# The table of turns of an eight-core transformer kernel, reordered for all five engines

**Profiler page.** How to read it: one execution, slowest core, us unless ns; L and a number is a source line. 1 busy time by engine, 2 the same in 40 slices (tenths; PEclk the granted TensorE clock), 3 DMA queues, 4 the chain that set the end, 5 groups by cost and what they waited for, 6 DMA issues and landing times.

```text
span 436.4 us, 7879 instructions; the slowest of 8 cores (430.9 to 436.4 us)
## 1 busy us (share of the span) xinstructions
PE 379.0 (87%) x2433; PEld 247.0 (57%) x2433; DVE 335.0 (77%) x1135; ACT 291.5 (67%) x787; POOL 163.5 (37%) x220
## 2 busy tenths in 40 slices
PE   2889899899999989999989879978868999988666
PEld 2656667546645656567745656755634555545344
DVE  3697544698699647888699557779999579887994
ACT  1116989777998998979886998843332548885122
POOL 5001346378559625576167445624033000000000
PEclk9998999999999999999999999999978579999679
DMA  6990000000000000000000002242315500000001
GB/s 160 249 268 19 2 0 3 0 3 0 2 1 2 2 0 2 0 2 2 0 2 0 2 2 89 54 94 65 88 31 141 121 3 5 1 3 2 1 0 48
DMA packets 15452, 15.99 MB, mean 37 GB/s; under 512 B 2110, under 2 KB 13096, under 8 KB 15400
## 3 DMA queue, kind: packets, MB, share of 16 engines
q1 hardware_dynamic: 15412, 15.50, 13.6%
HBM read 13.30 MB, written 2.10 MB: 35 GB/s over the span
## 4 chain that ended last, share of the span: by engine, by line
PE 42%; DVE 26%; ACT 18%; DMA 5%; issue 4%; POOL 2%; SPq 1%; DVEq 0%; POOLq 0%; ACTq 0%
ACT back L1106 9%; PE banks L888 6%; PE banks L894 6%; PE banks L901 5%; PE banks L871 4%; DVE neg_c L1223 4%; PE banks L820 4%; PE banks L839 3%; PE banks L803 3%; ACT front L1118 3%; PE banks L783 3%; PE banks L989 3%; DMA front<-bounce_k 2%; DVE back L1257 2%; PE banks L857 2%
## 5 line engine op out<-in xcount | busy, mean ns | idle before, releaser
L763 POOL TENSOR_TENSOR back<-back,rz 128x256 f32<-128x256 f32 x96 | 70.6, 758 | 74.3 <-DVE rz L1272 74.1
L1118 ACT ACTIVATE front<-banks 128x512 f32<-128x512 f32 (+3 forms) x116 | 70.8, 642 | 34.5 <-PE banks L894 22.3
L1118 ACT ACTIVATE back<-banks 128x512 f32<-128x512 f32 (+1 forms) x120 | 57.1, 495 | 42.6 <-PE banks L803 21.7
L1257 DVE CUSTOM_DVE_ANT_0 back<-banks,masks 128x128 f32<-128x128 f32 x192 | 52.5, 331 | 21.4 <-PE banks L839 21.2
L717 POOL TENSOR_TENSOR rstd<-rstd,minus_half 128x2 f32<-128x2 f32 x24 | 16.8, 699 | 135.5 <-DVE rstd L1330 135.4
L1106 ACT ACTIVATE back<-back,bias,qk_rn 128x128 f32<-128x128 f32 (+1 forms) x128 | 64.9, 512 | 0.4 <-DVE bias L1266 0.3
L894 PE MATMUL banks<-wqkv_b,shifted 128*128 128x512 f32 x96 | 50.1, 616 | 2.5 <-DVEq L1397 1.6
L1223 DVE TENSOR_REDUCE neg_c<-banks 128x2 f32<-128x512 f32 x64 | 42.1, 685 | 11.7 <-PE banks L783 11.1
L723 POOL TENSOR_TENSOR back<-back 128x512 f32<-128x512 f32 x32 | 40.5, 1274 | 12.5 <-DVE back L1393 12.2
L839 PE MATMUL banks<-front 64*128 64x128 f32 (+2 forms) x384 | 40.4, 333 | 4.8 <-DVE negmax L1257 2.3
L871 PE MATMUL banks<-front 128*64 128x128 f32 (+2 forms) x384 | 37.1, 319 | 2.0 <-ACT front L1118 1.6
(11 more groups left out here) (153 smaller groups left out, 781.5 us busy)
## 6 DMA issues: line engine op xcount, KB each, us to landing
front<-bounce_q SPq DMA_DIRECT2D x8, 288.0 KB
front<-bounce_k SPq DMA_DIRECT2D x24, 96.0 KB
wqkv_b<-in_wqkv_b SPq DMA_DIRECT2D x2, 768.0 KB
early<-in_wqkv_a SPq DMA_DIRECT2D x3, 256.0 KB, 6.6
bounce_q<-back SPq DMA_DIRECT2D x12, 64.0 KB, 1.8
bounce_k<-back SPq DMA_DIRECT2D x12, 64.0 KB
w<-in_w SPq DMA_DIRECT2D x2, 341.0 KB
normed<-in_x SPq DMA_DIRECT2D x4, 128.0 KB, 3.9
```

Of the source, the lines that this page charges most:

```text
L763: last = g.tensor_tensor(weights, weights, rz[L][:, two, t:t + 1].broadcast_to([P, 2, cols.stop - cols.start]), ALU.mult)
L1118: f(dst, src, func).then_inc(sem_taken(L, name), 1)
L1257: last = v.tensor_tensor_reduce(pair_probs[L][:, b, mine], ps(L, name)[:, cols_of(core, t)], masks[:, 0 if core == "A" else 1, mine], -1.0 ...
```

**Timings so far.**

- median of 3 runs: 437.85 us (437.31 to 463.75)
- profiled execution, its own time: 438.2 us
- span of its slowest core: 436.4 us
- spans of the 8 cores: 430.9 to 436.4 us
- TensorE matmul busy: 379.0 us, 87%
- VectorE busy: 335.0 us, 77%
- ScalarE busy: 291.5 us, 67%
- GpSimd busy: 163.5 us, 37%

**Task.**

```python
def _L0_ffn_ref(x, ...):                     # part B
    for l in range(DEPTH):
        x = _layer(x, wqkv[l], q_scale[l], k_scale[l], wo[l], ln_g[l], ln_b[l], w1[l], b1[l], w2[l], b2[l])
    return x
...
def _L1_ffn_ref(x, w_gate, w_up, w_down):    # part D
    gate = fp4_linear(x, w_gate)
    y = fp4_linear(x, w_up)
    h = jax.nn.silu(gate) * y
    return fp4_linear(h, w_down)
...
h = _layernorm(x, axis=-1) * (1 + ca) + sa
x = x + ga * _L0_attn_ref(h, L0_attn_Wqkv, L0_attn_Wo)       # part A
h = _layernorm(x, axis=-1) * (1 + cb) + sb
x = x + gb * _L0_ffn_ref(h, ...)                             # part B
...
h = _layernorm(x, axis=-1) * (1 + ca) + sa
x = x + ga * _L1_attn_ref(h, L1_attn_W_q, L1_attn_W_k, L1_attn_W_v, L1_attn_W_o)   # part C
h = _layernorm(x, axis=-1) * (1 + cb) + sb
x = x + gb * _L1_ffn_ref(h, L1_ffn_w_gate, L1_ffn_w_up, L1_ffn_w_down)             # part D
return x
```

**Patch.** All five strings of turns are replaced. The number of steps of each lane, their order within a lane, the instructions and the waits remain; what differs is how the lanes' steps follow each other on each engine. The diff is cut to the beginning and the end of the strings of TensorE and VectorE; those of SyncE, GpSimd and ScalarE change in the same way.

```diff
 TURNS = {
...
     "tensor": (
-        "b a c b a2 s c2 b c b a c a b s a2 c s c2 s a c2 b a b a b a c b2 a c s a s a c s a c d c a d3 b d2 s a b c "
-        "d b s d c a c a b a d s d c b d a c d2 b c a b d a c s2 b d c a c d a c b c a d c3 s c a s b a c2 d a2 s a "
...
-        "a3 d b c b a d a b d a b3 d b2 a3 d a b d b c a d b2 a b2 d b a b d3 a b a d b d b a d2 b2 d b d b2 d3 b2 "
-        "d2 b d3 b d4 b d a d a d b d b d2 b a b d2 a d b d "
+        "s c a b c s a c s b c s b a2 c b2 a2 c a2 c2 s c2 b s a c a b s a b a s b2 c a s a c a c d3 c a d2 b a b c "
+        "d b d2 s c a c a b d a b c s d2 c a s3 c b d a b a d c d c b a d c a d c a b c a c d s c2 s3 a d c a2 c b d "
...
+        "b d a b3 a b a d a d b a b2 d a b a2 b c a d b2 d3 a d a b d3 b d b2 d b d a d a b2 a d b d2 b d3 b4 d b a "
+        "d4 b d2 a d b2 d b2 a d2 b d2 b a d2 "
     ),
...
     "vector": (
-        "a c a b a c d c a3 c a c d c b c b a c b2 c b2 c s4 a s a s3 b a s3 c s2 c s a s b s a s4 c a b c a d c d s "
...
-        "c2 d b c d b d c3 a2 c b2 c d a3 d a3 d a b d b a c b d3 a d b2 d b2 a b d b2 a b d b d2 b a b d b a d b d "
-        "b d b d2 a2 b d2 a d3 a d a d2 b d b2 c b3 a d2 b2 d a b d b a b d9 b d a2 b d b d "
+        "b a d c a2 c2 a c d a c2 a2 b c b a b3 c3 s b a s4 a s2 c2 s b s a s a2 s3 c s3 a s5 b c d a d c a c d b2 a "
...
+        "d c a c d c d b d c b c a b a c d b2 a2 d a d a d a d2 a2 d b3 d b a2 b2 c d b2 d a b a b d b d a b d2 a b2 "
+        "d b a d b d2 a d b d a d3 a d a d2 a b2 d c b4 d2 a2 b2 d b d b d b d b d2 b d b d3 b a d a b d3 "
     ),
 }
```

**Predicted.** TensorE, busy for 379.0 of 436.4 us, was taken to bound most of the kernel. From 437.85 us, 1 + 2.4 + 0.5 us less gave about 434; the forecast was 434.5 us, range 427 to 442 us.

**Effect.** Run time went down by 0.75%.

| | before | after |
|---|---|---|
| time, median of 14 runs of each | 437.9 us | 434.79 us |
| ratio to before, 95% interval | 1 | 0.9925 [0.9904, 0.9947] |
| TensorE matmul busy, slowest core | 379.0 us | 375.2 us |
| spans of the 8 cores, profiled execution | 430.9 to 436.4 us | 427.8 to 432.8 us |

What follows compares the result with a forecast made beforehand.

Steps and rivals of the forecast that it cites:

- the end: Last 36 us, hanging on VectorE's quantisation steps; lanes b, d and a still end close together; gain of 1 us.
- the middle: 280 to 345 us: moving single steps around two transfers of keys may return a fifth of 11.8 us idle, about 2.4 us.
- the filled 250 us: 30 to 280 us, filled to 93% by four interleaved lanes: exchanges of one wait for another, gain of 0.5 us or so.
- the start: First 7.4 us wait for an input load; TensorE's first product is for lane c in both tables; nothing gained.
- TensorE's 379.0 us of busy time stay: Whole kernel: no instruction added or removed, so TensorE's busy time stays; only its 57 us of idle time can move.
- The way to the other side: 30 to 280 us: engines stand before ready work, 18.1 us lost grows by half; about 447 us, slower by 2%; chance 0.07.

**Why the prediction came true in its number and not in its places.**

Each core takes four lanes (its batch entries a to d) through parts A, B, C and D, and the table of turns sets in which order each engine serves them; a lead, below, is by how much earlier than in the kernel before a mark is reached, on the mean of the eight cores.

The time was forecast as 434.5 us with a range of 427 to 442 us, and measured as 434.79 us. The direction, the size and the forecast that no change over 2% was likely are right. The sum was 1 us at the end (from 400 us on), 2.4 us in the middle (280 to 345 us) and 0.5 us in the filled 250 us (30 to 280 us), with nothing at the start; that is 3.9 us, or 434.0 us, and the forecast stood half a microsecond above its own sum. That the number came out is luck as far as the places go, for the terms missed:

- **The start, "nothing is gained there": wrong, and the largest missing term.** The wait of 7.4 us for the first input is indeed unmoved. But TensorE was idle for 11.9 us in the first 30 us, so 4.5 us lay behind that wait, and I wrote them off with it. They were waits for VectorE to normalise inputs and to empty banks of q and k between its quantisation steps, and one of 0.8 us for ScalarE; their order is what the table sets. With the new turns for the first 45 us alone, TensorE passed from its first product to the modulation products in 22.6 us where it had needed 24.7 us (means of the eight cores), the lead was 2.2 us when the last lane left part A at 111 us and still 2.2 us when the first lane split its keys at 272 us, and the kernel was faster, ratio 0.9946 [0.9909, 0.9984].
- **The middle, 2.4 us from moving steps around the two transfers of keys: not there.** With the new turns from 290 us on and the old ones before, the ratio was 0.9985 [0.9957, 1.0012], which leaves room for 1.9 us at most where this term and the next make 3.4 us. In the kernel after, two transfers of keys stayed on the chain of work, with 5.64 and 4.11 us where they had 6.00 and 4.80 us.
- **The end, 1 us: not seen.** The same run has the middle and the end together; a gain of 1 us at the end alone lies within its interval and is not excluded.
- **The filled 250 us, 0.5 us: right in kind, undersized.** With the new turns up to 130 us the lead grew by 1.1 us between the first exponential and the end of part A, where it did not grow with those of the first 45 us alone, and TensorE was busy for 29.53 instead of 28.44 us in the 30 us from 85 on (core 4). From 130 to 290 us the new order added nothing: the leads at the split of keys were 3.1 us without it and 2.9 us with it.
- **That TensorE's 379.0 us of busy time stay and only its 57 us of idle time can move: it came out the other way round.** On the slowest core TensorE's busy time went from 379.0 to 375.2 us and its idle time from 57.4 to 57.6 us. On the mean of the eight cores it stands idle 2.7 us less up to 130 us and 2.6 us more after that, and is busy for 2.7 us less. The instructions are the same; their busy time moves with the granted clock, and its mean over the cores lay between 372.7 and 376.2 us in six kernels profiled once each. The new turns up to 130 us alone did cut the idle time, from 57.6 to 53.8 us on the mean of the cores of one execution.
- **The way to the other side** was a real one. An order that does not fit can make this kernel slower: with a seam at one step count for all engines, old turns first, it took 439.53 us, ratio 1.0044 [1.002, 1.0068], probably by the steps displaced at that seam; and VectorE's new order at the start without the other engines' put it 1.6 us behind at the first split of keys. In the table as a whole the loss is small: the new turns from 290 us on, alone, made the mean of the eight cores' spans 1.1 us longer, and the slowest core, which is the metric, no longer than before.

The main cause, outright: the new order lets TensorE and the engines that feed it wait less in the first 130 us, by about 3 us on the average of the cores, some 1.9 us of it in the first 45 us and 1.1 us in part A; the new order of parts B to D adds nothing to it that is clear of noise. The new turns for the first 130 us alone gave the ratio 0.9924 [0.989, 0.9958], on four executions, the whole table 0.9925 [0.9904, 0.9947]. That an early lead is passed on unshortened fits what the Trainium skill says in its page "PSUM — Partial Sum Buffer", section "Engine vs sequencer instructions": VectorE, ScalarE and GpSimd take their instructions strictly in order, and matmuls too start and complete in program order. Once all four lanes and all engines are ahead, the same order later repeats the same waits; the lead of 2.2 us at 111 us was 2.2 us at 272 us. That is shown up to the split of keys. At the end of the whole table's kernel the mean of the eight cores' spans was 429.9 us, where the kernel before had 431.2 and 431.6 us in two other sets of executions: only 1.3 to 1.7 of the 3.0 us are left in the mean core. The slowest core kept about 3 us because the cores ended closer together (standard deviation 2.0 us, before 3.0).

What is not explained: which single moves of the 79 or so first steps bring the start's lead, and how much of it needs ScalarE's new order.

**What to carry to other kernels.**

Split a stretch of idle time at the wait you cannot move before you write the stretch off: behind a 7.4 us wait for a load stood 4.5 us that the order of work decided. When an order is changed on several in-order engines at once, ablate it in time, with a seam for each engine where both orders have done the same work, and read the lead at fixed marks in the trace on all cores; a change of one engine's order alone, or one seam for all of them, measures its own displaced steps. A lead that all lanes share by a quarter of the span can last. Where the metric is the slowest core, read the mean of the cores beside it: an order can cost the mean core time and still leave the slowest one where it was.

**What the runs showed of the hardware that was not expected.**

Most of the difference between the spans of the cores arises from 330 us on, with the granted clock. The cores of the run with new turns up to 130 us (spans, mean granted clock):

```profile
core 2: 432.1 us, clock 0.941
...
core 5: 426.8 us, clock 0.968
core 6: 424.9 us, clock 0.968
core 7: 433.3 us, clock 0.945
```

They passed the split of keys within 3 us of each other and end 8.4 us apart. From 330 to 430 us TensorE was busy for 85.6 us with 583 matmuls on core 2, at a granted clock of 0.83, and for 76.4 us with 581 matmuls on core 6, at 0.92. The stretch from 330 to 357 us shows it within the kernel before, first core 2, then core 7 of the same execution (x is the number of instructions, PEclk the granted clock, PEld TensorE's weight loads):

```profile
core 2: us, PE busy (x) PEld busy (x) DVE busy (x) ACT busy (x) POOL busy (x), PEclk, DMA share, GB/s
330.00:357.00 27.00, 25.83 (x166) 14.21 (x158) 18.25 (x34) 12.05 (x24) 2.42 (x4) 0.62 0.31 76
```

```profile
330.00:357.00 27.00, 23.45 (x211) 12.69 (x213) 23.19 (x47) 14.50 (x31) 3.42 (x5) 0.93 0.34 92
```

TensorE is busy on both; at a granted clock of 0.62, mostly the lower level of 1.2 GHz, it got 166 matmuls done, at 0.93, mostly 2.4 GHz, 211. The metric is the slowest core, so it counts the worst of eight such draws. The draw differs with the order of parts C and D: in the same 27 us the eight cores had 0.87 to 0.99 in the kernel after and 0.85 to 1.00 with the new turns from 290 us on alone; with the old turns there they had 0.62 to 0.93 before, and 0.62 to 1.00 both with the new turns up to 130 us and with those up to 290 us.

```profile
330.00:357.00 27.00, 24.67 (x230) 13.45 (x228) 24.80 (x53) 16.97 (x35) 2.75 (x5) 0.99 0.23 65
```

That is core 2 after. Over the timed runs, the new turns from 290 us on made the mean of the eight cores' spans 1.1 us longer (432.7 us beside 431.6 us) and brought the cores closer together (standard deviation 2.4 us where before had 3.0), and in the slowest core the two about cancel, which fits the ratio of 0.9985 of that half of the change. The page "TensorE: Matmul & The Clock Gate" of the Trainium skill, section "Part 1: The HAM clock gate", says that the monitor's window runs freely beside the program and that the same kernel therefore shows another number of slow matmuls from run to run; cores 2 and 7, with one program and 166 and 211 matmuls in the same stretch, fit that, though no run here shows the window itself.
